# Causal mask added by TensorE into the scores, with other planner constants and an earlier first placement of maxima

## What was changed

The masked maxima on VectorE (an add of a 512 wide mask and a maximum in one custom instruction a head) become the plain reduction that the other jobs already use, one for both heads. In their place TensorE adds the mask: after the two score matmuls of a diagonal job it multiplies a bf16 identity by a bf16 128x128 mask into the last 128 columns of each head, accumulating in PSUM. The planner's constants are others, and its cost of a diagonal job moves from VectorE (64 ns) to TensorE (107 ns). The first step's `maxrows` are put right behind its `maxima`, and the DMA queue sends the second block's projected parts behind the first step's maxima instead of ahead of them. GpSimd also makes the bf16 identity, and TensorE's first instruction waits for it and the mask.

```diff
--- before.py
+++ after.py
@@ -16,16 +16,15 @@
 BLK = 512
 TPB = BLK // P
 MASKED = -1.0e30
-LOWEST = -3.0e38
 LN_EPS = 1e-5
 
 
 HALVES = 2
-LEAD = (12000, 11000, 8000, 8000)
+LEAD = (14000, 6000, 4000, 6000)
 PATIENCE = 100
 HOLD = 20
 EAGER = 4
-LATENCY = 450
+LATENCY = 500
 SPLIT_MAXIMA = 1600
 PLACE_MAXIMA = 3600
 JOB_COLUMNS = 60
@@ -132,8 +131,8 @@
         if kind == "scores":
             _, m, B, g, t, c, hp = item
             w = width(B, t, c)
-            clock["tensor"] += 0.42 * w + 8
-            slots[m % 2] = clock["vector"] = max(clock["vector"], clock["tensor"] + LATENCY) + 2.08 * w + 64 + 64 * (c == B)
+            clock["tensor"] += 0.42 * w + 8 + 107 * (c == B)
+            slots[m % 2] = clock["vector"] = max(clock["vector"], clock["tensor"] + LATENCY) + 2.08 * w + 64
             job += 1
             if job in step_end:
                 put(("maxima", step_end[job]))
@@ -229,6 +228,9 @@
     assert D == P and H * HD == D and ZEROS_AT + HALVES <= HALF
 
     plan, tail = make_plan(NB, G)
+
+    plan.remove(("maxrows", 0))
+    plan.insert(plan.index(("maxima", 0)) + 1, ("maxrows", 0))
     n_units = sum(1 for i in plan if i[0] == "probs")
 
     def experts(w):
@@ -341,8 +343,8 @@
 
 
         ident = sb("ident", [P, P], F32)
-
-        mask_qk = sb("mask_qk", [P, BLK], BF16)
+        ident_bf = sb("ident_bf", [P, P], BF16)
+        mask_qk = sb("mask_qk", [P, P], BF16)
         x_sb = sb("x_sb", [P, NT, D], F32)
         xT = sb("xT", [P, 2, BLK], F32)
         wT = sb("wT", [P, 4, D], F32)
@@ -624,8 +626,6 @@
             stack_k(0, slice(0, 2), first_k_stacked)
             stack_q(0, slice(2, PAIRS), q_stacked[0])
             stack_k(0, slice(2, PAIRS), k_stacked[0])
-            send(0, 1)
-            send(1, 1)
             for it in plan:
                 if it[0] == "v_in" and it[1] >= 2:
                     send(0, it[1])
@@ -642,6 +642,8 @@
                                      max_rows[HALVES * i:HALVES * (i + 1), s % 2, :].bitcast(F32)
                                      ).then_inc(max_rows_placed[s % 2], 16)
                     if s == 0:
+                        send(0, 1)
+                        send(1, 1)
                         stack_q(1, slice(0, PAIRS), q_stacked[1])
                         stack_k(1, slice(0, PAIRS), k_stacked[1])
                     if EXPERT_LOADS_AT <= s < EXPERT_LOADS_AT + NE:
@@ -685,12 +687,13 @@
             pool.affine_select(out=ident[:, :], in_=ident[:, :], compare_op=ALU.not_equal, fill=1.0,
                                base=0, pattern=[[-1, P]], channel_multiplier=1).then_inc(pool_step, 1)
             pool.wait_ge(pool_step, 3)
-            pool.affine_select(out=mask_qk[:, BLK - P:BLK], in_=mask_qk[:, BLK - P:BLK], compare_op=ALU.is_ge, fill=MASKED,
+            pool.tensor_copy(ident_bf[:, :], ident[:, :]).then_inc(pool_step, 1)
+            pool.affine_select(out=mask_qk[:, :], in_=mask_qk[:, :], compare_op=ALU.is_ge, fill=MASKED,
                                base=0, pattern=[[-1, P]], channel_multiplier=1).then_inc(pool_step, 1)
             for i, bias in enumerate((bv, bo)):
                 pool.dma_start(bias_vo[:, i, :], bias.rearrange("(a d) -> a d", a=1).to_broadcast([P, D])
                                ).then_inc(bias_vo_loaded, 16)
-            pool.wait_ge(pool_step, 4)
+            pool.wait_ge(pool_step, 5)
 
             for b in range(NB):
                 pool.memset(k_stack[:, b, :, :].bitcast(F32), -1.0).then_inc(k_filled, 1)
@@ -704,7 +707,7 @@
                 pool.memset(order[:, e:e + 1], float(E - e)).then_inc(consts_ready, 1)
             for w, (a, b) in enumerate(tiles):
                 pool.memset(hot_before[:, a + w, :], 0.0).then_inc(consts_ready, 1)
-            steps = 4
+            steps = 5
             pool.memset(minus_half[:, :], -0.5).then_inc(pool_step, 1)
             steps += 1
             pool.wait_ge(pool_step, steps)
@@ -975,18 +978,8 @@
                     w = min(BLK, P * (TPB * B + t + 1) - BLK * c)
                     s = G * B + g
                     dve.wait_ge(scores_ready, m + 1)
-                    if c < B:
-                        dve.tensor_reduce(out=part_max[:, s % 2, t, 2 * hp:2 * hp + 2, c], in_=score_ps[:, m % 2, :, 0:w],
-                                          axis=AX.X, op=ALU.max).then_inc(scores_read, 1)
-                    else:
-                        if m == 0:
-                            dve.wait_ge(pool_step, 4)
-                        for i in range(2):
-                            here = score_ps[:, m % 2, i, 0:w]
-                            last = dve.tensor_tensor_reduce(out=here, in0=here, in1=mask_qk[:, BLK - w:BLK], scale=1.0, scalar=LOWEST,
-                                                            op0=ALU.add, op1=ALU.max,
-                                                            accum_out=part_max[:, s % 2, t, 2 * hp + i:2 * hp + i + 1, c])
-                        last.then_inc(scores_read, 1)
+                    dve.tensor_reduce(out=part_max[:, s % 2, t, 2 * hp:2 * hp + 2, c], in_=score_ps[:, m % 2, :, 0:w],
+                                      axis=AX.X, op=ALU.max).then_inc(scores_read, 1)
                 elif kind == "maxima":
                     s = it[1]
                     B = s // G
@@ -1174,7 +1167,7 @@
             mm, turn = pe.matmul, pe.transpose
 
 
-            pe.wait_ge(pool_step, 3)
+            pe.wait_ge(pool_step, 5)
             pe.wait_ge(qk_loaded, 32)
             for i in range(2):
                 last = turn(score_ps[:, 1, 0, i * P:(i + 1) * P], w_nat[:, i, :], ident[:, :])
@@ -1253,7 +1246,11 @@
                     for i in range(2):
                         rows = slice(HALF * i, HALF * (i + 1))
                         last = mm(score_ps[:, m % 2, i, 0:w], q_stack[rows, B % 2, 2 * g + hp, t * P:(t + 1) * P],
-                                  k_stack[rows, c, 2 * g + hp, 0:w], start=True, stop=True)
+                                  k_stack[rows, c, 2 * g + hp, 0:w], start=True, stop=c < B)
+                    if c == B:
+                        for i in range(2):
+                            last = mm(score_ps[:, m % 2, i, w - P:w], ident_bf[:, :], mask_qk[:, :],
+                                      start=False, stop=True)
                     last.then_inc(scores_ready, 1)
                 elif kind == "maxrows":
                     s = it[1]
```

## What the kernel has to compute

```python
q, k, v = (proj(W, b) for W, b in ((Wq, bq), (Wk, bk), (Wv, bv)))   # (1, 16, 2048, 8)
scores = einsum('bhqd,bhkd->bhqk', q, k) * scale
scores = where(k_pos > q_pos, -inf, scores)
m = max(scores, axis=-1, keepdims=True)
p = softmax(scores - m, axis=-1)
out = einsum('bhqk,bhkd->bhqd', p, v) @ Wo.T + bo
x = layernorm(x + out)
x = layernorm(x + ffn(x))          # ffn: 8 experts, top-1, and a shared expert
```

## Baseline

| | |
|---|---|
| time, median of 3 runs (lowest to highest) | 615.99 us (610.24 to 620.13) |
| profiled execution | 613.2 us, span 610.9 us |
| TensorE matmul busy | 533.3 us (87%) |
| VectorE busy | 463.6 us (76%) |
| ScalarE busy | 352.2 us (58%) |
| GpSimd busy | 141.2 us (23%) |
| chain that ended last | TensorE 61%, VectorE 11%, DMA 9%, ScalarE 8%, issue 5% |
| masked maxima (L986) | first at 21.4 us, last at 440.5 us |

### Its profile

One profiled execution on the slowest core, in us unless ns is written; L12 is line 12 of the kernel. 1 busy time (PEld: TensorE's weight loads), 2 busy tenths in 40 slices (PEclk: granted clock), 3 DMA queues, 4 the chain that ended last, 5 costly groups with the idle time before them and its releaser, 6 DMA issues.

```text
span 610.9 us, 10274 instructions
## 1 busy us (share of the span) xinstructions
PE 533.3 (87%) x3241; PEld 247.0 (40%) x3241; DVE 463.6 (76%) x1125; ACT 352.2 (58%) x803; POOL 141.2 (23%) x218
## 2 busy tenths in 40 slices
PE   5368989999999998999999999999999989998590
PEld 3234444444434443343434344334343345654270
DVE  3675799989999898897999889889725145767373
ACT  3013666565676666777677777777779843322240
POOL 9701220211101121010101001010130570244614
PEclk9655799999999999999999999999989997999885
DMA  6735000570001480100000000000010121221313
GB/s 159 160 95 98 3 3 1 138 127 5 26 2 28 107 130 2 28 1 27 1 21 9 0 28 2 1 2 2 1 33 23 31 49 31 39 59 34 48 36 94
DMA packets 21748, 25.70 MB, mean 42 GB/s; under 512 B 2992, under 2 KB 18104, under 8 KB 21176
## 3 DMA queue, kind: packets, MB, share of 16 engines
q1 hardware_dynamic: 19728, 21.77, 15.5%
q0 software_dynamic: 1536, 3.15, 2.9%
q10 hardware_dynamic: 432, 0.13, 0.1%
HBM read 16.39 MB, written 8.26 MB: 40 GB/s over the span
## 4 chain that ended last, share of the span: by engine, by line
PE 61%; DVE 11%; DMA 9%; ACT 8%; issue 5%; SPq 3%; POOL 1%; another core or an unknown queue 1%; POOLq 0%; ACTq 0%; DVEq 0%
PE out_ps L1293 19%; PE ring_ps L1276 16%; PE score_ps L1255 9%; ACT probs L857 6%; DMA q_stack<-max_rows 5%; DVE part_max L979 4%; PE score_ps L1382 4%; DVE score_ps L986 3%; PE ring_ps L1399 2%; DMA k_stack<-parts_dram 2%; SPq L600 1%; PE ring_ps L1263 1%; PE ring_ps L1391 1%; DMA qk_parts<-xs_dram,after_q 1%; PE ring_ps L1302 1%
## 5 line engine op out<-in xcount | busy, mean ns | idle before, releaser
L857 ACT ACTIVATE probs<-ring_ps 128x512 f32<-128x512 f32 (+3 forms) x611 | 280.6, 541 | 126.2 <-PE ring_ps L1276 124.5
L979 DVE TENSOR_REDUCE part_max<-score_ps 128x2 f32<-128x1024 f32 x192 | 227.3, 1221 | 26.8 <-PE score_ps L1255 25.5
L1276 PE MATMUL ring_ps<-q_stack,k_stack 64*128 64x512 f32 (+3 forms) x611 | 184.5, 424 | 18.4 <-ACT probs L857 12.6
L1255 PE MATMUL score_ps<-k_stack,q_stack 64*128 64x512 f32 (+3 forms) x640 | 154.2, 436 | 19.0 <-DMA k_stack<-parts_dram 9.3
L1293 PE MATMUL out_ps<-probs,v_aug 128*32 128x512 f32 (+3 forms) x1280 | 153.6, 553 | 1.4 <-POOL probs L728 0.8
L1276 PEld LDWEIGHTS ring_ps<-q_stack,k_stack 64*128 64x128 f32 x611 | 89.1, 190 | 124.6 <-ACT probs L857 103.1
L986 DVE CUSTOM_DVE_ANT_0 score_ps<-score_ps,mask_qk 128x128 f32<-128x128 f32 (+3 forms) x256 | 118.9, 519 | 22.1 <-PE score_ps L1255 21.4
L1255 PEld LDWEIGHTS score_ps<-k_stack,q_stack 64*128 64x128 f32 x640 | 74.5, 196 | 90.6 <-DVE part_max L986 32.0
L728 POOL TENSOR_SCALAR_AFFINE_SELECT probs<-probs 128x512 f32<-128x512 f32 x64 | 40.8, 637 | 171.8 <-ACT probs L857 171.5
L1293 PEld LDWEIGHTS out_ps<-probs,v_aug 128*32 128x32 f32 x1280 | 25.6, 109 | 37.1 <-issue 16.3
L986 DVE DVE_READ_ACCUMULATOR2_ANT part_max<- 128x1 f32 x256 | 36.5, 143 | 0.0
(11 more groups left out here) (175 smaller groups left out, 407.8 us busy)
## 6 DMA issues: line engine op xcount, KB each, us to landing
parts_dram<-qk_parts SPq DMA_DIRECT2D x16, 256.0 KB, 3.5
q_stack<-parts_dram SPq DMA_DIRECT2D x12, 256.0 KB
k_stack<-parts_dram SPq DMA_DIRECT2D x6, 512.0 KB, 14.3
sorted_dram<-after_q SPq DMA_DIRECT2D x30, 64.0 KB, 1.7
x_sb<-in_L_attn_x_dram SPq DMA_DIRECT2D x4, 256.0 KB, 5.9
q_stack<-max_rows SPq DMA_DIRECT2D x64, 4.0 KB
w_gu<-n_L_ffn_expert_gate_dram SPq DMA_DIRECT2D x8, 128.0 KB, 2.2
w_gu<-in_L_ffn_expert_up_dram SPq DMA_DIRECT2D x8, 128.0 KB, 2.3
```

The costliest lines, as they stand in the source:

```text
L857: act.activation(probs[:, n % RING, 0:w], bank(it)[:, 0:w], ACT.Exp, scale=SCALE).then_inc(probs_ready, 1)
L979: dve.tensor_reduce(out=part_max[:, s % 2, t, 2 * hp:2 * hp + 2, c], in_=score_ps[:, m % 2, :, 0:w], axis=AX.X, op=ALU.max).then_inc(score ...
L1255: last = mm(score_ps[:, m % 2, i, 0:w], q_stack[rows, B % 2, 2 * g + hp, t * P:(t + 1) * P], k_stack[rows, c, 2 * g + hp, 0:w], start=True ...
L1276: mm(bank(it)[:, 0:w], k_stack[rows, j // TPB, u, j % TPB * P:(j % TPB + 1) * P], q_stack[rows, B % 2, u, skip:BLK], start=True, stop=True ...
```

## Measured

Change in run time: +1.2%.

The kernel became slower: 622.01 us median (619.18 to 625.07) against 615.73 us for the kernel before, a ratio of 1.0119 with a 95% interval of 1.0084 to 1.0154. The profiled execution has a span of 618.4 us, 7.5 us more than before.

The account below looks back on a forecast made before the run. The prediction took VectorE's maxima of the scores to pace the late attention, though the path is mostly TensorE's. It summed 616 - 20 (relief) + 5 (mask matmuls) - 2 (first maxima) = 599 us, between 582 and 617.

Parts of the forecast that it names:

- VectorE's relief: Masked maxima on VectorE, 155.4 us for 128 jobs, become plain reductions of about 98 to 105 us, giving back 50 to 58 us.
- The bound: In the attention from 350 to 400 us no engine is full; VectorE, busy 43.49 of 50 us, is nearest and its maxima pace.
- What of it comes back: Of VectorE's 50 us, two fifths shorten the run, about 20 us: 18 us of masked maxima in the chain and some waits.
- The price of the mask matmuls: 256 matmuls on TensorE cost 14 us if they stream, at most 44 us without overlap; about 5 us land on the path.
- The first maxima: Placed at once, they make TensorE stand 2 or 3 us but start first exponentials and second block's loads earlier: -2 us.
- the smaller leads: The planner's smaller leads only shift work; no time was given to them in the sum.
- The way to the other side: TensorE is the real bound, half of 44 us lands on the path, exponentials wait for maxima: 628 us; slower, chance 0.11.

## Afterwards

### Why the prediction was wrong

It forecast 599 us, between 582 and 617, and the kernel took 622.01 us, slower by 1.2%. The main cause is that TensorE, and not VectorE, paces the attention, and that the 256 mask matmuls cost it more than VectorE's relief and the two other parts give: the changed kernel took 604.95 us with the mask matmuls left out and 622.69 us with the same number of equal matmuls put back elsewhere on TensorE, where no maximum waits for them. Those 17.7 us are the loss; without them the change is a gain of 1.8%. The waits of the kernel before had pointed to TensorE: VectorE waited 26.8 + 22.1 = 48.9 us for scores ahead of its maxima, and TensorE for maxima only 6.5 + 2.4 = 8.9 us (us in total, times, longest us):

```profile
PE score_ps L1255 <- DVE part_max L986: 6.5, 15, 0.8
...
PE score_ps L1255 <- DVE part_max L979: 2.4, 5, 1.0
```

- **The bound.** The prediction said that no engine is full, that VectorE is nearest to it (43.49 of 50 us late in the attention), and so that the maxima pace that stretch. That step failed. The same row has TensorE at 48.88 of 50 us, and the waits above pointed to TensorE too. The runs settled it. With plain reductions and no mask at all, in the order of the kernel before, VectorE's busy time fell by 19.8 us, its waiting for scores grew by 19.0 us, and the time fell by 3.8 us. An engine that is 87% busy, but turns nearly all that it is relieved of into waiting for another, does not set the pace. TensorE does not set it the whole time either, as the price of the mask matmuls below shows.
- **VectorE's relief, taken as 50 to 58 us.** It was 18.3 us of busy time. The sum added two rows, 118.9 us of custom instructions and 36.5 us of accumulator reads, whose records overlap: taken once they are 123.9 us, against 100.5 us for the plain reductions. This mistake was there to be seen before the run.
- **What of it comes back, taken as 20 us.** It was 3.8 us (0.6%, interval 0.1% to 1.1%).
- **The price of the mask matmuls, taken as 14 us of TensorE with about 5 us on the path.** A pair holds TensorE for 0.21 us in the trace at full clock, or 128 x 0.21 = 27 us for all (an estimate from that trace), and 17 to 19 us of these landed in the time. The bounds of the prediction, 14 to 44 us, held the 27; what failed is the choice of the lower bound, and the claim that the gaps in which TensorE waits for maxima would swallow most. Over the same work at nearly full clock, against the kernel with the mask matmuls left out, TensorE was busier by 17.3 us (346.09 instead of 328.79) and the stretch was longer by 11.9 us, so its gaps took up 5.4 us. The 14 us came from the slope of the columns, and the columns are the smaller part: with 8 columns instead of 128 a pair still held TensorE for 0.13 us, and of the 11.9 us only 2.2 came back.
- **The first maxima, taken as -2 us, and the smaller leads, said to shift work only.** Alone they gave 0.6% (3.8 us, interval 0.1% to 1.1%) and 0.4% (2.5 us, interval 0.0% to 0.8%). The direction held for the one, and the other gained a little. Of the two reasons given for the first, the earlier loads show in the trace (with the early placement alone TensorE waited 3.0 us for stacked keys instead of 9.3 us) and the earlier exponentials do not: the first one starts at 43.3 us instead of 42.9 us. In the changed kernel it starts at 49.0 us, but the half clock ends earlier, at about 58 us instead of 69 us, and by 100 us as many value matmuls were recorded as before (136 in both), so against the kernel before the loss arises behind that point. The sign that was forecast thus rests on one of its two reasons.
- **The way to the other side** that the prediction named, TensorE as the real bound with half of 44 us on the path and 628 us at the end, was the true mechanism, somewhat too dear in the matmuls; its other part, that smaller leads make the exponentials wait at a cost, did not show, as the smaller leads lost nothing alone. Slower by over 2% had a chance of 0.11, and nothing in the range reached above 617 us.

On the fixed part of a mask matmul: the score and probability matmuls use halves of 64 rows, and with no mask between them a weight load starts under running matmuls: a probability unit's at 317.50 us in the changed kernel's trace, 0.23 us ahead of its matmul and under score matmuls that run from 317.40 us. The mask's identity takes all 128 rows, and the weight load of the probability unit behind a pair starts only with that unit's matmul, at 320.88 us. The Trainium skill, in "TensorE: Matmul & The Clock Gate", section "The mechanism", says that a weight load overlaps with matmuls in flight only where the row groups differ. The trace fits that rule, but no run separates it from other fixed costs. Between matmuls on half rows a mask matmul took 0.21 / 2 = 0.105 us here; the Trainium skill, in "TensorE: Matmul & The Clock Gate", section "Back-to-back issue gap", gives about 81 ns a matmul at 128 columns in a steady stream, and the measurement decides.

### What to carry to other kernels

Before work is moved from one engine to another, take the waits of both: if the one that gets lighter already waits for the one that gets heavier (here 48.9 us ahead of the maxima, against 8.9 us the other way), its relief turns into more waiting and the other's new work into time. Add rows of one line only after looking at a timeline of them, because records that overlap count twice. Price a short matmul by what it holds the engine from its start to the next start, 0.21 us a pair here, and not by its columns.

### What was not expected of the hardware

- A bf16 matmul on 128 rows between matmuls on halves of 64 rows has a price that its columns explain to little more than a third: a pair of 128 columns held TensorE for 0.21 us, and a pair of 8 columns for 0.13 us.
- The accumulator read of a custom VectorE instruction (0.14 us) mostly runs under the next one: 512 records that add up to 155.4 us took 123.9 us.
- TensorE's clock came back from half to full at very different times: in one trace each, about 69 us in the kernel before, 58 us in the changed one, and after 84 us when the mask alone was moved, though from 70 to 84 us TensorE was busy for 13.74 of 14 us by its records, with a granted clock of 0.50. Whether the order of the program moves that point is not shown, as runs of one kernel differ too: the kernel before took 611.07 us at a mean granted clock of 0.944 and 619.60 us at one of 0.919.
